# Merged sink and quantized stage in another order, 16-bit bias product, ones column in the values, four read-back buffers, parameter loads ahead of the read-backs

### What is the reference?

```python
# layer 0, experts: each of 8 experts takes its k = 512 best tokens
scores = softmax(xt @ Wr);  G, idx = top_k(scores.T, k)
X_e = einsum(gelu(einsum(xt[idx], W1) + b1), W2) + b2
out = zeros(N, D).at[idx.reshape(-1)].add((G[..., None] * X_e).reshape(E * k, D))

# layer 1, attention: 16 heads of 8; context = 4 sink keys + the last 64 keys;
# with the causal mask only the last 68 rows of a batch see anything, others give 0
logits = where(mask, q @ ctx_k * scale, -inf)
out = nan_to_0(softmax(logits)) @ ctx_v @ Wo

# layer 1, feed-forward: x and weight quantized in blocks of 32 to an FP6 grid
y = (q_x * scale_x) @ (q_w * scale_w).T + bias
```

### Which lines change?

Seven things are changed. The sums over the exponentials on VectorE go, and a column of ones in the values gives them in the product instead. The bias is split by GpSimd into three BF16 parts on three groups of 32 partitions, and is added by one BF16 matmul against 1/32. The orders of the engines in the merged stage are new, and so are the banks of the first linear groups. Read-backs have four buffers, two of them over tiles that are no longer read. They are issued from the last expert stage's queue, behind all parameter loads. The one-hot of the token lists and the add of a read-back are cut into four instructions each. The zeroing for the sink attention moves behind the gathers of its inputs.

```diff
 # chosen_experts
+    halves = hd.rearrange("p a f n -> p a (f n)").rearrange("p a (t d) -> p a t d", t=NT)
+    fetched = [halves[:, 0, :, :], halves[:, 1, :, :], yd[:, 0, :, :],
+               x16.rearrange("p a n -> p (a n)").bitcast(FP32).rearrange("p (t d) -> p t d", t=NT)]
     def read_back(sp):
         for e in range(SPARSE):
             sp.wait_ge(scattered[e % 4], scatters(e) + 16 * ST)
-            after(sp, summed, e)
+            sp.wait_ge(summed, max(1, e - 2))
...
         def one_hot(e):
             after(dve, listd, e - 1)
-            nc.vector.tensor_tensor(hot_low[:, e % 2, :, :], lowf[:, :, DENSE + e].unsqueeze(2).broadcast_to([128, NT, 128]),
-                                    lanes.unsqueeze(1).broadcast_to([128, NT, 128]), ALU.is_equal).then_inc(hotd, 1)
+            for c in range(NCH):
+                ts = slice(4 * c, 4 * c + 4)
+                last = nc.vector.tensor_tensor(hot_low[:, e % 2, ts, :], lowf[:, ts, DENSE + e].unsqueeze(2).broadcast_to([128, 4, 128]),
+                                               lanes.unsqueeze(1).broadcast_to([128, 4, 128]), ALU.is_equal)
+            last.then_inc(hotd, 1)
...
         def add_fetched(e):
             dve.wait_ge(summed, e + 1)
-            dve.wait_ge(back_loaded[e % 2], 16 * (e // 2 + 1))
-            nc.vector.tensor_tensor(acc[:, :, :], acc[:, :, :], fetched[:, e % 2, :, :], ALU.add).then_inc(summed, 1)
+            dve.wait_ge(early.loaded[e % 4], early.loads[e % 4] + 16 * (e // 4 + 1))
+            for c in range(NCH):
+                ts = slice(4 * c, 4 * c + 4)
+                last = nc.vector.tensor_tensor(acc[:, ts, :], acc[:, ts, :], fetched[e % 4][:, ts, :], ALU.add)
+            last.then_inc(summed, 1)
 # experts (last layer), SyncE: where the read-backs now stand
         load(0, 0)
         load(1, 1)
+        s.before_b2(sp)
 # sink_attention
-    v = sb.big("s1_v", [C, B, 128], FP32)
+    v = sb.big("s1_v", [C, B, H, DH + 1], FP32)
-            last = nc.tensor.matmul(banks[6 + b][0:C, DH * h:DH * h + DH], pT[:, b, h, :], v[:, b, DH * h:DH * h + DH],
+            last = nc.tensor.matmul(summed_bank(b)[:, h, :], pT[:, b, h, :], v[:, b, h, :],
-    def sums(dve, b):
-        dve.wait_ge(ed, b + 1)
-        k.links(dve, nc.vector.reduce_sum(r[:, b, :], z[:, b, :, :], AX.X))
-        k.links(dve, nc.vector.reciprocal(r[:, b, :], r[:, b, :]))
     def weigh(dve, b):
         dve.wait_ge(ov, b + 1)
+        k.links(dve, nc.vector.reciprocal(r[:, b, :], summed_bank(b)[:, :, DH]))
...
 # quantized_linear
-    T_BANK, M_BANK = [5, 5, 0, 2, 4], [5, 5, 1, 3, 5]
+    T_BANK, M_BANK, ADDED = [5, 0, 2, 4, 0], [5, 1, 3, 5, 1], [0, 0, 0, 1, 2]
+    def split_bias(pool):      # GpSimd, ahead of the gathers: 7 chained instructions on 32 or 96 x 128
...
-            nc.tensor.matmul(o, k.ones32[0:1, :], bias[0:1, :], start=True, stop=False)
+            nc.tensor.matmul(o, k.share16[:, :], bias16[:, :], start=True, stop=False)
 # sink_beside_quantized, vector (ffn1 = linear, att1 = sink attention)
         att1.block_keys(dve)
         ffn1.steps(dve, 0)
+        att1.mask(dve, 0)
+        att1.mask(dve, 1)
         ffn1.round(dve, 0)
-        att1.mask(dve, 0)
         ffn1.scale(dve, 1)
-        att1.mask(dve, 1)
         ffn1.steps(dve, 1)
+        att1.weigh(dve, 0)
+        ffn1.round(dve, 1)
         ffn1.add(dve, 0)
-        att1.sums(dve, 0)
-        ffn1.round(dve, 1)
-        att1.sums(dve, 1)
         ffn1.scale(dve, 2)
+        att1.weigh(dve, 1)
         ffn1.steps(dve, 2)
-        ffn1.add(dve, 1)
-        ffn1.round(dve, 2)
-        att1.weigh(dve, 0)
-        att1.weigh(dve, 1)
         att1.add(dve, 0)
         att1.add(dve, 1)
         ln2.stat(dve, 4)
-        ln3.stat(dve, 0)
+        ffn1.round(dve, 2)
+        ffn1.add(dve, 1)
         ffn1.scale(dve, 3)
         ffn1.steps(dve, 3)
-        ln3.stat(dve, 1)
-        ffn1.add(dve, 2)
+        ln3.stat(dve, 0)
         ffn1.round(dve, 3)
         ffn1.scale(dve, 4)
         ffn1.steps(dve, 4)
+        ffn1.round(dve, 4)
+        ffn1.add(dve, 2)
+        ln3.stat(dve, 1)
+        ln3.stat(dve, 2)
+        ffn1.add(dve, 3)
-        ffn1.add(dve, 3)
-        ffn1.round(dve, 4)
-        ln3.stat(dve, 2)
         ln3.stat(dve, 3)
 # the same, tensor
         att1.scores(pe, 0)
+        att1.scores(pe, 1)
+        att1.turn(pe, 0)
+        att1.values(pe, 0)
+        att1.turn(pe, 1)
         ffn1.turn(pe, 0)
-        att1.scores(pe, 1)
+        att1.values(pe, 1)
         ffn1.product(pe, 0)
-        att1.turn(pe, 0)
-        att1.turn(pe, 1)
+        att1.turn_out(pe, 0)
         ffn1.turn(pe, 1)
-        att1.values(pe, 0)
-        ffn1.product(pe, 1)
-        att1.values(pe, 1)
-        ffn1.turn(pe, 2)
-        att1.turn_out(pe, 0)
         att1.turn_out(pe, 1)
-        ffn1.product(pe, 2)
         att1.out(pe, 0)
         att1.out(pe, 1)
+        ffn1.product(pe, 1)
+        ffn1.turn(pe, 2)
+        ffn1.product(pe, 2)
         ffn1.turn(pe, 3)
+        ln3.turn(pe, 0)
         ffn1.product(pe, 3)
-        ln3.turn(pe, 0)
+        ffn1.turn(pe, 4)
         ln3.turn(pe, 1)
-        ffn1.turn(pe, 4)
         ffn1.product(pe, 4)
```

More of the change, by code:

```diff
@@ L80, in constants @@
     k.ones16 = sb("ones16", [128, 128], BF16)
-    k.ones32 = sb("ones32", [128, 128], FP32)
+    k.share16 = sb("share16", [96, 128], BF16)
     k.lower16 = sb("lower16", [128, 128], BF16)
@@ L120, in gpsimd @@
         nc.gpsimd.memset(k.ones16[:, :], 1.0).then_inc(k.made, 1)
-        nc.gpsimd.memset(k.ones32[:, :], 1.0).then_inc(k.made, 1)
+        nc.gpsimd.memset(k.share16[:, :], 1.0 / 32).then_inc(k.made, 1)
         nc.gpsimd.memset(k.half[:, :], -0.5).then_inc(k.made, 1)
@@ L261, in early_weights @@
     s.split_ready = lambda eng, e: eng.wait_ge(split_done, ops(e))
+    s.loaded = loaded
+    s.loads = [sum(16 if e < dense else 32 for e in range(n, E, STAGED)) for n in range(STAGED)]
     def load(sp, e, stage):
@@ L864, in chosen_experts @@
     yg = sb.big(name + "_yg", [128, SPARSE, ST, 128], FP32)
-    fetched = hd.rearrange("p a f n -> p a (f n)").rearrange("p a (t d) -> p a t d", t=NT)
+    halves = hd.rearrange("p a f n -> p a (f n)").rearrange("p a (t d) -> p a t d", t=NT)
+    fetched = [halves[:, 0, :, :], halves[:, 1, :, :], yd[:, 0, :, :],
+               x16.rearrange("p a n -> p (a n)").bitcast(FP32).rearrange("p (t d) -> p t d", t=NT)]
     assert sb.at <= early.top
@@ L877, in chosen_experts @@
     consts = sem(name + "_consts_loaded")
-    rows_out, back_loaded = sem(name + "_rows_out"), [sem(name + "_back%d" % n) for n in range(2)]
+    rows_out = sem(name + "_rows_out")
     summed = sem(name + "_summed")
@@ L894, in join @@
         ts = slice(4 * c, 4 * c + 4)
-        k.links(dve, nc.vector.tensor_tensor(acc[:, ts, :], acc[:, ts, :], fetched[:, (SPARSE - 1) % 2, ts, :], ALU.add))
+        k.links(dve, nc.vector.tensor_tensor(acc[:, ts, :], acc[:, ts, :], fetched[(SPARSE - 1) % 4][:, ts, :], ALU.add))
     s.join = join
@@ L926, in sync @@
         sp.dma_start(rows[:, :, D:W], G[:, :, :]).then_inc(rows_out, 16)
-    s.read_back = Stage()
+    s.beside_lists = lambda pool: None
     def read_back(sp):
@@ L932, in read_back @@
             sp.wait_ge(scattered[e % 4], scatters(e) + 16 * ST)
-            after(sp, summed, e)
+            sp.wait_ge(summed, max(1, e - 2))
             if e < SPARSE - 1:
-                sp.dma_start(fetched[:, e % 2, :, :], sums[e][:, :, :]).then_inc(back_loaded[e % 2], 16)
+                sp.dma_start(fetched[e % 4], sums[e][:, :, :]).then_inc(early.loaded[e % 4], 16)
             else:
@@ L938, in read_back @@
                     ts = slice(4 * c, 4 * c + 4)
-                    sp.dma_start(fetched[:, e % 2, ts, :], sums[e][:, ts, :]).then_inc(back[c], 16)
-    s.read_back.sync = read_back
+                    sp.dma_start(fetched[e % 4][:, ts, :], sums[e][:, ts, :]).then_inc(back[c], 16)
+    s.read_back = read_back
     def gpsimd(pool):
@@ L971, in gpsimd @@
         nc.gpsimd.tensor_scalar(pick[:, 0:DENSE, :], pick[:, 0:DENSE, :], 1.0 / WS, 1.0, ALU.mult, ALU.mult).then_inc(prepared, 1)
+        s.beside_lists(pool)
         pool.wait_ge(rows_out, 16 * (NCH + 1))
@@ L1394, in experts @@
     b2_added = sem(name + "_b2_added")
+    s.before_b2 = lambda sp: None
     GATES = {0: ("T", 0), 1: ("T", 1), 2: ("M", 0), 3: ("M", 1), 4: ("T", 2), 5: ("T", 3), 6: ("M", 2), 7: ("M", 3)}
@@ L1640, in sink_attention @@
     maskd = sem("s1_masked")
-    gat, zero = sem("s1_gathered"), k.share("memset_done", 1)[0]
+    gat, zero = sem("s1_gathered"), k.share("memset_done", 2)[0]
     qkv, qkv_set, kbd_set = sem("s1_qkv"), sem("s1_qkv_set"), sem("s1_kbd_set")
@@ L1660, in turned_bank, with summed_bank @@
         return score_bank(b, g)
+    def summed_bank(b):
+        return banks[6 + b][0:C, 0:H * (DH + 1)].rearrange("p (h d) -> p h d", d=DH + 1)
     def set_zero(pool):
+        nc.gpsimd.memset(v[:, :, :, :], 1.0).then_inc(zero, 1)
```

(61 more changed lines are left out.)

### Where does the old version spend its time?

One profiled execution on the slowest core, in us unless ns is written; L12 is line 12 of the kernel. 1 busy time (PEld: TensorE's weight loads), 2 busy tenths in 40 slices (PEclk: granted clock), 3 DMA queues, 4 the chain that ended last, 5 costly groups with the idle time before them and its releaser, 6 DMA issues.

```text
span 1084.6 us, 22495 instructions
## 1 busy us (share of the span) xinstructions
PE 875.4 (81%) x7656; PEld 638.1 (59%) x7656; DVE 742.3 (68%) x1777; ACT 615.6 (57%) x1145; POOL 430.8 (40%) x489
## 2 busy tenths in 40 slices
PE   5899999999999997869806857898454269999994
PEld 3577788887787875545603736233343247676763
DVE  4677777777777745757748566444557668888886
ACT  3565666665666655236406135887350547888885
POOL 2654544554544503088834030000440643344442
PEclk9899999999999996999955556999766659999998
DMA  5720000100000002011650000000000000101001
GB/s 193 267 65 21 1 19 0 34 0 0 0 0 0 2 2 67 18 39 45 195 156 0 1 1 1 1 2 2 0 1 0 1 20 12 30 19 29 19 10 39
DMA packets 37819, 35.55 MB, mean 33 GB/s; under 512 B 6568, under 2 KB 28544, under 8 KB 37760
## 3 DMA queue, kind: packets, MB, share of 16 engines
q1 hardware_dynamic: 35968, 31.00, 9.4%
q0 software_dynamic: 1792, 3.79, 1.3%
HBM read 23.43 MB, written 11.34 MB: 32 GB/s over the span
## 4 chain that ended last, share of the span: by engine, by line
PE 49%; DVE 20%; POOL 12%; ACT 9%; issue 7%; DMA 2%; SPq 0%; POOLq 0%; DVEq 0%; ACTq 0%
PE psum L493 9%; PE psum L465 5%; PE psum L1473 4%; PE psum L479 4%; PE psum L1485 4%; POOL m_w L1441 3%; ACT x L190 3%; PE psum L2178 3%; POOL m_sums L958 3%; PE psum L445 2%; ACT area L2293 2%; DVE a_nmax L648 2%; POOL area L693 2%; PE psum L440 2%; DVE area L640 2%
## 5 line engine op out<-in xcount | busy, mean ns | idle before, releaser
L577 ACT ACTIVATE area<-psum,a_nmax 128x128 f32<-128x128 f32 (+2 forms) x192 | 105.0, 582 | 110.3 <-DVE a_nmax L648 96.5
L493 PE MATMUL psum<-area 128*128 128x129 f32 x1152 | 157.4, 282 | 3.2 <-DVE acc L659 1.8
L693 POOL TENSOR_TENSOR area<-area 128x512 f32<-128x512 f32 x64 | 81.1, 1267 | 180.2 <-DVE area L641 180.1
L493 PEld LDWEIGHTS psum<-area 128*128 128x128 f32 x1152 | 138.6, 192 | 13.3 <-issue 3.9
L648 DVE TENSOR_REDUCE a_nmax<-psum 128x1 f32<-128x128 f32 (+7 forms) x128 | 97.0, 758 | 70.7 <-PE psum L468 68.7
L181 POOL TENSOR_TENSOR ln_rstd<-ln_var_eps,half_exponent 128x4 f32<-128x4 f32 (+2 forms) x38 | 39.6, 1043 | 234.3 <-DVE ln_var_eps L176 233.6
L465 PE MATMUL psum<-area 128*128 128x512 f16 (+3 forms) x576 | 115.9, 329 | 5.2 <-ACT area L549 3.6
L1569 DVE TENSOR_TENSOR area<-area 128x512 f16<-128x512 f32 x128 | 88.2, 731 | 27.1 <-ACT area L1540 24.3
L587 ACT ACTIVATE area<-psum 128x128 f32<-128x128 f32 (+2 forms) x192 | 87.1, 489 | 25.9 <-PE psum L479 25.9
L1473 PE MATMUL psum<-area 128*128 128x512 f16 x384 | 96.3, 388 | 6.6 <-POOL area L1447 4.3
L1534 ACT ACTIVATE area<-psum,m_b1T 128x512 f32<-128x512 f32 x128 | 85.2, 687 | 28.3 <-DVE area L1569 18.0
(11 more groups left out here) (315 smaller groups left out, 1719.4 us busy)
## 6 DMA issues: line engine op xcount, KB each, us to landing
m_sums<-area SPq DMA_DIRECT2D x28, 256.0 KB, 3.7
m_w<-L_ffn_W_in SPq DMA_DIRECT2D x32, 128.0 KB, 2.2
area<-L_ffn_W_in SPq DMA_DIRECT2D x15, 256.0 KB, 3.2
x<-L_attn_x_in SPq DMA_DIRECT2D x4, 256.0 KB, 5.0
m_rows<-x SPq DMA_DIRECT2D x4, 256.0 KB, 2.4
area<-m_sums SPq DMA_DIRECT2D x4, 256.0 KB, 3.7
out<-x SPq DMA_DIRECT2D x4, 256.0 KB, 2.3
area<-L_attn_w_aq_in SPq DMA_DIRECT2D x1, 512.0 KB, 5.9
```

What stands on the lines that cost most here:

```text
L493: last = nc.tensor.matmul(o, PT[:, no % RING, j, :], vo[:, b, 4 * g + j, 0:129], start=(g == 0 and j == 0), stop=(4 * g + j == ORDER[p]))
L577: last = nc.scalar.activation(P[:, p % 2, 512 * hf:512 * hf + m], S[sl + hf][:, 0:m], ACT.Exp, bias=nmax[:, p % 2:p % 2 + 1])
L693: nc.gpsimd.tensor_tensor(qk32[:, r % 2, :], t1[:, (r + 1) % 2, :], t2[:, (r + 1) % 2, :], ALU.add).then_inc(qk_sum, 1)
```

### How long did it take before?

| | |
|---|---|
| time, median of 3 | 1086.36 us (1085.86 to 1086.55) |
| profiled execution, its own time / its span | 1086.39 us / 1084.6 us |
| busy: PE, DVE, ACT, POOL | 875.4, 742.3, 615.6, 430.8 us |
| chain that ended last | PE 49%, DVE 20%, POOL 12%, ACT 9%, issue 7%, DMA 2% |

### What was predicted before the run?

It took GpSimd's scatter chain, the weight quantization's wait for the last parameter load, and the merged stage's bias products and VectorE waits as the bounds. 4.5 + 4 + 8.5 = 17 us less gave 1069 us, range 1059 to 1079.

### What happened to the run time?

Faster: a run takes 1.5% less time than it did.

The changed kernel takes 1069.65 us (median of 4, 1067.46 to 1071.2) against 1086.11 us before: a ratio of 0.9849 with a 95% interval of 0.9832 to 0.9866, or 16.4 us less. Forecast were 17 us less, 1069 us. The profiled execution took 1069.13 us, its span is 1067.3 us.

What follows compares the result with a forecast made beforehand.

Steps and rivals of the forecast that it cites:

- Cut instructions: Experts' scatters, 501 to 550 us: adds and one-hots in four pieces hold GpSimd up less; 4 to 5 us back.
- Hand-over: Before the join at 565.39 us: with loads ahead, weight quantization fills the read-back wait; join about 4 us sooner.
- Merged stage: 581 to 648 us: 16-bit bias at about a quarter, two sums off VectorE, new order; 8 to 9 us less.
- bunched normalizations: End of the merged stage: last normalizations bunch up and give back 2 to 3 us of 11 us gained.
- VectorE's new waits: Merged stage, new order: VectorE waits for the first scores, and the first product comes behind both values.
- The new order: Merged stage: softmax starts sooner; walking the order gave 11 us less to the last statistics.
- The slower outcome that was priced: Late first product 8 us, queued final normalizations 4 us, cut instructions' 6 us on the chain: 1088 us; slower 0.03.

### Why the time came out at 1069.65 us, and what of the forecast held

The main cause is the bias product. In the linear layer of the merged stage it was an FP32 matmul to a tile, and with its product a tile took 1.45 us of TensorE; as one BF16 matmul the pair takes 0.64 us, and VectorE, which adds the products, had waited for just these groups. With the merged stage left as before and only the bias product made 16-bit, the kernel went from a ratio of 0.9940 to 0.9875, 7.1 us, and the stage from 70.3 to 61.1 us. The second cause is the place of the read-backs in SyncE's queue: moved alone behind the parameter loads, it gave 5.5 us (3.7 to 7.4). The column of ones instead of two sums of 1.27 us makes the stage 1.6 us shorter; the kernel with it stands at 0.9841 against 0.9875, but the intervals overlap, so its worth to the whole kernel isn't shown. The rest of the change added nothing that the runs can tell.

The forecast was a sum of three terms, 4.5 us for scatters, 4 us for the hand-over to the next stage and 8.5 us for the merged stage, 17 in all. 16.4 were measured. That the total came so close is luck: the first term gave nothing that the runs can tell, the third gave 12.85 us instead of 8.5, and the errors cancelled.

- **Cut instructions, 4.5 us: the saving was forecast where it happens, and doesn't reach the end.** The step that failed is that the chain from 501 to 550 us is GpSimd's, one scatter after another, so that what GpSimd saves comes off the time. GpSimd was held up by VectorE's long instructions: six gathers of 2.5 to 3.8 us became one, and the last scatter was issued 4.4 us sooner (552.5 to 548.1 us). But the changed kernel with uncut instructions took 1067.83 us, no more than the 1069.65 us with them. What ends last in front of the join is the sixth of the seven arrays and not the last one: the landing of its last scatter and then its read-back, 6.28 and 6.26 us in the changed kernel, with the DMA engines 74% busy from 540 to 556 us. Uncut, that scatter started 1.5 us later and landed 0.8 us sooner, in 3.98 us. Read-backs set the pace there by the traces: in seven of the eight kernels traced, with the cut and without, the sixth read-back went out 6.4 to 6.9 us after the fifth, although the scatter in between had started anywhere from 0.3 to 3.1 us behind the fifth. So an earlier scatter mostly took longer to land. The Trainium skill (DMA: Bandwidth & Descriptors, section on queues, rings and completion order) says that each DMA engine takes turns between the queues that have work for it; that would lengthen a landing, but no run here takes the transfers apart, and why a scatter lands only with the read-back ahead of it stays open. Two smaller readings were off as well: the trace has five long scatters and not six (2.0 to 2.6 us, 6.4 us above 0.97 in all), and an add in four pieces took VectorE 2.50 us instead of 2.29, 0.2 us more and not 0.5.
- **Hand-over, 4 us: the size right, the mechanism in part.** The weight quantization waited for a parameter load behind the last read-back, as forecast. The join comes 4.7 us sooner with that alone undone, and the kernel is 5.5 us faster. But the quantization was to fill the wait for the read-back, and it doesn't: it still stands between the last add and the join, and it is the wait of 4.53 us in front of it that went.
- **Merged stage, 8.5 us: 12.85 us in the trace, and not mainly by the order.** The term was mis-sized in two places. The bias was to fall to about a quarter; taken of its 0.72 us to a tile that is 0.54 us less. A tile got 0.81 us cheaper, since the bias fell to 0.10 and the FP32 product next to it, which the forecast left as it was, from 0.72 to 0.54. And the 2 to 3 us that bunched normalizations were to give back didn't come: from the last statistics to the next attention's first product it is 3.04 us before and after. VectorE's new waits, for the first scores and the first product, were there, but they came to 1.4 and 3.8 us.
- **The new order: little of the gain.** The forecast took its 11 us from a walk through the new order with the cheap bias and without the sums, and didn't say how much was the order's. With the orders of before and everything else of the change the kernel took 1070.48 us, ratio 0.9841 against 0.9849. In the trace the new order saves 2.1 us of stage once the bias is cheap. With the bias left in FP32, order and column of ones together save 4.2 us (70.3 to 66.2), where the cheap bias alone saves 9.2. Both remove the same waits of VectorE, so their gains don't add.
- **The slower outcome that was priced:** 8 us for a late first product, 4 us for a queue of final normalizations and 6 us of extra VectorE time on the chain (these three on top of 1069 give 1087 us; 1088 was written). The wait for the first product was 3.8 us, the end behind the last statistics took the same 3.04 us as before, and the cut add in front of the join cost 0.2 us more.

Some of it stays open. With the FP32 bias back in the changed kernel the join came at 555.6 us, 4.3 us before that of the changed kernel, and this hid half of the 8.7 us by which the stage had grown. There the last scatter into the sixth array started 0.2 us ahead of the fifth read-back and landed in 2.83 us; whether that order of the two belongs to the kernel or is chance was not separated. In the changed kernel's trace the first gather starts 2.6 us later than before (462.6 against 460.0 us), at a granted clock of 0.84 between 430 and 462 us. Of the four traces with the split of the bias on GpSimd two show such a dip (0.84 and 0.79, first gathers at 462.6 and 461.9 us) and two show 1.00 (460.4 and 459.1 us); the four without it show 0.95 to 1.00 and 460.0 to 461.0 us. Whether the split has to do with the dip isn't settled. And 1.1 us are lost behind the stage, most of it by 750 us; what takes them wasn't tried.

### What carries over to other kernels?

Look for the cheap-looking helper matmul in the same data type as the real one: here a product of one row of ones cost as much TensorE time as the 128-row product beside it, and it stood under the longest waits. Make the work under a wait cheaper before reordering around it, and time each alone, since both take away the same wait and their gains don't add. When an engine that feeds busy DMA engines (74% here) is sped up, look at the landing, not at the issue, for what arrives, and find out which of its transfers the next stage really waits for: in this kernel it was the sixth array's, not the last one's. And look at what a semaphore that counts all loads really waits for: moving some loads in a queue was worth 5.5 us.

### What did the runs show of the hardware that was not expected?

An FP32 128x128 product is not a fixed cost: by the distance of starts its pair of passes took 0.72 us between FP32 bias products and 0.54 us between BF16 ones, both at a granted clock of 0.50, the lower level of 1.2 GHz. A BF16 bias product of 96 rows took 0.10 us in the same place, where the FP32 one of a single row took 0.72.

A GpSimd gather of 0.94 us took 2.5 to 3.0 us where VectorE ran a one-hot of 2.28 us with two SBUF inputs, and a scatter of 0.97 us up to 2.85 us beside an add of 2.29 us. With four pieces of 512 elements in their place nearly all took 0.94 to 1.5 us. The longest gather (3.79 us before, 3.27 us in the changed kernel) stands beside a dense run of short VectorE instructions, and it stayed.

In seven of eight traces a scatter that started 0.3 to 3.1 us behind the issue of a 1 MB read-back landed only 6.4 to 6.9 us after that issue, whenever it had started; the one that started 0.2 us ahead of it landed in 2.83 us.
